# An attention and routed-FFN block on one core: projection reordered with two piece buffers, one norm chain for batches 1 to 3, ScalarE's attention loop written out

## The chip, the cores and the metric

The kernel runs on one core of a Trainium2 chip (trn2). The metric is the device time of one execution in microseconds (us). Three runs of the kernel before gave 987.53, 987.48 and 982.73 us, median 987.48; one more execution was profiled and took 985.52 us. Five engines work side by side and meet at semaphores: TensorE (PE in the profile), VectorE (DVE), ScalarE (ACT), GpSimd (POOL) and SyncE (SP), which issues the transfers.

## The reference, cut to what matters

Four sequences of 1024 tokens with 128 features go through a pre-norm attention of 16 heads (head size 8) with rotary tables, and then through a pre-norm feed-forward layer of eight experts of which each token takes the best-scored one.

```python
x = x + attn(layernorm(x), Wq, Wk, Wv, Wo)      # x: (4, 1024, 128)
x = x + ffn(layernorm(x), wr, br, w1, b1, w2, b2)

def attn(x, Wq, Wk, Wv, Wo):                    # B, S, D = 4, 1024, 128; H = 16
    q, k, v = (x @ Wq.T), (x @ Wk.T), (x @ Wv.T)
    q = q * cos - roll(q, 1) * sin              # k likewise, per head
    scores = einsum('bhqd,bhkd->bhqk', q, k) / sqrt(8)
    ctx = einsum('bhqk,bhkd->bhqd', softmax(scores), v)
    return ctx @ Wo.T
```

## The kernel before, in words

The program is written by hand, engine by engine: each engine has its own instruction list, and semaphores order them. A block ends with a barrier of all engines. There are four blocks one after the other: projection (`project_inputs`), attention (`attend`), `route` and `expert_ffn`. The change touches the first two.

**Projection.** It works on one batch of 1024 tokens (`S`), eight tiles of 128 rows (`TILES`), at a time, four times (`B`). For a batch, in this order:
- VectorE normalises. `row_norms` (L150 to L181) takes statistics and aggregates of the eight tiles, adds epsilon (L170), waits for ScalarE's square root (L337), and makes `rstd` in four small steps (L173 to L179). Then eight `tensor_scalar` write the normalised rows `xn` (L304).
- TensorE transposes the rows into `tp_ps` (L370); ScalarE copies them to `xn_t` (L343); TensorE multiplies them by the query and key weights (L377) and the value weights (L383).
- Queries and keys are float32 and leave as three bfloat16 pieces whose sum is the float32 value (`qk_pieces`). VectorE multiplies by the rope table (`qk_rot`, L312) and casts the first piece (L316). GpSimd subtracts it (`qk_rest`, L279), ScalarE casts the second piece from the rest (L354), GpSimd subtracts again and writes the third (L283). All of it once for q and once for k.
- ScalarE copies the values into `v_stage` (L351), eight small copies, before its second pieces.
- SyncE sends q, k (L251) and the values (L255) to DRAM (`q_parts`, `k_parts`, `v_ones`). After batch 1 it issues the twelve loads of attention's first max stacks (`load_max_stacks`, L141 and L147), then batches 2 and 3.

The order around the change is set by these lists and by three waits: VectorE casts a first piece only when the pieces of the batch before have left (`parts_out`), ScalarE writes `v_stage` only when the values of the batch before have left (`v_out`), and VectorE writes `qk_rot` only when GpSimd has made the rests of the batch before (`rest_done`). Batches 1 and 2 are a hardware loop (`Fori`) on VectorE and ScalarE, 1 to 3 on TensorE and GpSimd, 2 and 3 on SyncE.

**Attention.** Sixteen iterations (`NIT`), one for four heads of one batch. In each, TensorE makes 64 score tiles (L619), 16 steps of products with the values (L630), and the 32 pairs of score tiles whose row maxima VectorE takes for the next iteration (L600, L538). ScalarE takes the exponential of each score tile (L574), four to a step, and copies the context out twice (L564). Before the first iteration VectorE takes 32 maxima and nothing else can go on. On ScalarE iterations 0 and 15 are written out and 1 to 14 are seven passes of a loop over pairs; so they are on TensorE.

```python
            iteration(0, 0, first=True)
            with act.Fori(0, NIT // 2 - 1) as pair:
                iteration(2 * pair + 1, 1)
                iteration(2 * pair + 2, 0)
            iteration(NIT - 1, 1)
```

## Time and profile before

| what | us |
|---|---|
| median of three runs | 987.48 |
| lowest and highest of them | 982.73, 987.53 |
| the profiled execution | 985.52 |
| its span, first to last instruction | 983.7 |
| busy: PE, DVE, ACT, POOL | 889.5, 766.6, 635.3, 152.0 |
| projection | 0 to 77.7 |
| attention | 77.7 to about 784 |
| routing and experts | from there to 983.7 |

The profile is one execution. A row of its timeline gives the start in us from the span's start, the time that the row covers, the engine, the line in the kernel, the operation, what it writes and reads, how many instructions the row merges, and in brackets how long the engine stood idle before it and what released it. "PEld" is TensorE's weight load, "SPq" is SyncE's queue: its time is the issue of a transfer and not the transfer. Where an instruction waits for a port after it has started, its own duration is longer.

### The profile page before, as it was taken

To read this page: it belongs to the slowest core of one execution; us is meant where nothing else is said; L and a number is where in the kernel's file an instruction comes from. 1 tells how busy PE (TensorE), PEld (TensorE's weight loads), DVE (VectorE), ACT (ScalarE), POOL (GpSimd) and SP (SyncE) were. 2 spreads that over 40 slices of the span, in tenths; PEclk is the share of its full clock that TensorE was granted. 3 is DMA by queue.
4 is the path that set the end of the run, shared out by engine and by line. 5 is a ranking of instruction groups with operands and counts; after the bars stand their busy time and mean duration, and the time that the engine had idled before them with its cause. 6 is when DMAs were issued, how large, how long until landed. Compare 5 with 4: busy or idle time off the path is not lost. (4 is left out here: it accounts for less than half of the span.)

```text
span 983.7 us, 20111 instructions
## 1 busy us (share of the span) xinstructions
PE 889.5 (90%) x5618; PEld 314.9 (32%) x5619; DVE 766.6 (78%) x1095; ACT 635.3 (65%) x1211; POOL 152.0 (15%) x272
## 2 busy tenths in 40 slices
PE   4634799999999999999999999999999789987996
PEld 2310121222222222222222222222221178866986
DVE  6928799999999999989999999899993057753654
ACT  2230288888888888888888888888888711103442
POOL 4551000000000000000000000000000013432554
PEclk9765599999999999999999999999999979997999
DMA  4455141423414233241432414234153074336773
GB/s 118 175 163 187 45 131 37 118 72 94 109 50 135 59 94 103 61 140 46 108 86 78 125 46 124 68 88 114 49 140 114 22 222 171 109 87 184 233 209 90
DMA packets 60825, 108.32 MB, mean 110 GB/s; under 512 B 19962, under 2 KB 35581, under 8 KB 54672
## 3 DMA queue, kind: packets, MB, share of 16 engines
q1 hardware_dynamic: 51808, 90.75, 32.0%
q10 hardware_dynamic: 6192, 10.75, 3.9%
q0 software_dynamic: 2784, 6.32, 1.8%
q8 instruction: 20, 0.33, 0.1%
q14 instruction: 21, 0.17, 0.1%
HBM read 82.47 MB, written 25.78 MB: 110 GB/s over the span
## 5 line engine op out<-in xcount | busy, mean ns | idle before, releaser
L538 DVE TENSOR_REDUCE neg_max<-m_ps 128x1 f32<-128x1024 f32 x512 | 601.8, 1219 | 60.3 <-PE m_ps L600 59.1
L574 ACT ACTIVATE probs<-s_ps 128x512 f32<-128x512 f32 x1024 | 553.9, 597 | 138.1 <-PE s_ps L619 133.5
L619 PE MATMUL s_ps<-exp_q,exp_k 75*128 75x512 bf16 x1024 | 311.7, 386 | 3.6 <-ACT probs L574 3.6
L630 PE MATMUL o_ps<-probs,v_sb 128*9 128x512 f32 x2048 | 268.6, 596 | 0.9 <-ACT probs L574 0.7
L600 PE MATMUL m_ps<-max_k,max_q 56*128 56x512 bf16 x1024 | 171.5, 399 | 31.7 <-DVE neg_max L538 16.3
L619 PEld LDWEIGHTS s_ps<-exp_q,exp_k 75*128 75x128 bf16 x1024 | 60.3, 97 | 291.5 <-ACT probs L574 289.3
L600 PEld LDWEIGHTS m_ps<-max_k,max_q 56*128 56x128 bf16 x1024 | 48.7, 93 | 182.7 <-issue 116.4
L513 POOL TENSOR_TENSOR neg_pieces<-neg_t,zero_row 128x32 bf16<-128x32 f32 x32 | 8.0, 251 | 632.8 <-DVE neg_t L544 632.8
L630 PEld LDWEIGHTS o_ps<-probs,v_sb 128*9 128x9 f32 x2048 | 30.5, 88 | 106.3 <-ACT probs L574 89.7
L1174 DVE TENSOR_TENSOR pre<-h_ps,b_sb 128x512 f32<-128x512 f32 x39 | 27.0, 692 | 40.2 <-PE h_ps L1236 36.0
L1254 PE MATMUL y_ps<-w_sb,hid 128*128 x312 | 44.2, 285 | 1.7 <-DVE final L1188 0.8
L1236 PE MATMUL h_ps<-x_t,up 128*128 128x128 f32 x312 | 43.5, 284 | 0.8 <-ACT x_t L1212 0.7
L1021 PE MATMUL warm_ps<-before_sb 128*128 128x256 bf16 x346 | 42.9, 279 | 0.0
L1157 POOL DMA_INDIRECT out<-final,row_in x39 | 38.9, 998 | 20.6 <-POOL gate_pool L1154 19.2
L1212 ACT COPY x_t<-xt_ps 128x128 f32<-128x128 f32 x39 | 10.4, 266 | 48.1 <-PE xt_ps L1247 47.5
L1254 PEld LDWEIGHTS y_ps<-w_sb,hid 128*128 128x128 f32 x312 | 38.4, 194 | 5.2 <-issue 4.4
L1236 PEld LDWEIGHTS h_ps<-x_t,up 128*128 128x128 f32 x312 | 39.6, 199 | 1.7 <-ACT x_t L1212 1.4
L1219 ACT ACTIVATE hid<-pre 128x512 f32<-128x512 f32 x39 | 24.6, 630 | 22.3 <-DVE pre L1174 18.2
L377 PE MATMUL qk_ps<-xn_t,wqk_sb 128*128 128x512 f32 x32 | 21.0, 816 | 18.5 <-ACT xn_t L343 18.5
L1021 PEld LDWEIGHTS warm_ps<-before_sb 128*128 128x128 bf16 x346 | 34.8, 101 | 4.3
L797 POOL DMA_INDIRECT sorted_rows<-rows,slot x32 | 31.1, 971 | 9.0 <-issue 8.1
L810 DVE CAST before_sb<-before_f 128x256 bf16<-128x256 f32 x1 | 0.3, 295 | 37.9 <-PEq L399 37.9
(117 smaller groups left out, 428.0 us busy)
## 6 DMA issues: line engine op xcount, KB each, us to landing
max_q<-q_parts SPq DMA_DIRECT2D x68, 192.0 KB
max_k<-k_parts SPq DMA_DIRECT2D x68, 192.0 KB
up<-w ACTq DMA_DIRECT2D x39, 256.0 KB, 3.2
exp_q<-q_parts SPq DMA_DIRECT2D x48, 192.0 KB
exp_k<-k_parts SPq DMA_DIRECT2D x48, 192.0 KB
ctx_raw<-ctx_sb SPq DMA_DIRECT2D x32, 256.0 KB, 2.2
raw<-ctx_raw SPq DMA_DIRECT2D x8, 1024.0 KB, 6.3
row_in<-sorted_rows SPq DMA_DIRECT2D x39, 128.5 KB
```

Of the source, the lines that this page charges most:

```text
L538: nc.vector.tensor_reduce(neg_max[:, hf, col:col + 1], m_ps[u % 2][:], mybir.AxisListType.XY, ALU.max, negate=True).then_inc(m_free, 1)
L574: nc.scalar.activation(probs[t % 2][:, j, :], s_ps[s_bank(par, n)][:], ACT.Exp, scale=QK_SCALE).then_inc(exp_done, 1)
L600: last = nc.tensor.matmul(m_ps[u % 2][:, kh, :], max_q[par][rows, j, qc * P:(qc + 1) * P], max_k[par][rows, j, kh * HALF:(kh + 1) * HALF], ...
L619: nc.tensor.matmul(s_ps[s_bank(par, n)][:], exp_k[par][0:SCORE_ROWS, j, kc * P:(kc + 1) * P], exp_q[par][0:SCORE_ROWS, j, hf * HALF:(hf + ...
L630: last = nc.tensor.matmul(o_ps[j * QUAD:j * QUAD + VW, :], v_sb[par][:, kc, j, :], probs[t % 2][:, j, :], start=(kc == 0), stop=(kc == TIL ...
L797: nc.gpsimd.indirect_dma_start(sorted_rows, bass.IndirectOffsetOnAxis(ap=slot[h][:, c:c + 1], axis=0), rows[k][:, c, :], None).then_inc(se ...
L1021: nc.tensor.matmul(warm_ps[:, 0:2 * P], before_sb[:, 1, :], warm, start=True, stop=True)
L1157: nc.gpsimd.indirect_dma_start(out, bass.IndirectOffsetOnAxis(ap=token, axis=0), final[p][:], None, bounds_check=B * S - 1, oob_is_err=Fal ...
L1174: nc.vector.tensor_tensor(pre[p % 2][:], h_ps[p % 2][:], b1_sb[:, bass.ds(e, 1), :].rearrange("p o c -> p (o c)").unsqueeze(2).to_broadcas ...
L1219: nc.scalar.activation(hid[p % 2][:], pre[p % 2][:], ACT.Gelu).then_inc(hid_ready, 1)
L1236: last = nc.tensor.matmul(h_ps[p % 2][:, f, :], up[p][:, f * P:(f + 1) * P], x_t[p][:], start=True, stop=True)
L1254: last = nc.tensor.matmul(y_ps[q % 2][:, 0:D], hid[q % 2][:, f, :], w2_sb[:, bass.ds(e, 1), f, :].rearrange("p o d -> p (o d)"), start=(f ...
```

## The change

- **Pieces.** `qk_pieces` becomes two buffers that batches take in turn, with a semaphore each for q and k (four `parts_out`). A batch's first piece waits for the batch two before it to have left.
- **Norms.** Statistics, `mv` and `rstd` are kept for all 32 tiles. VectorE runs one chain for batch 0 and one for the 24 tiles of batches 1 to 3, both before its first product with the rope table. The rows of batch b + 1 are written (eight `tensor_scalar`) behind the two products of batch b.
- **First piece.** ScalarE casts it, not VectorE. ScalarE's order in a batch is now: first piece of q, value copies, first piece of k, copy of the next batch's turned rows, second pieces of q and k.
- **Table.** A square root of one unused column makes ScalarE load its table at the start.
- **TensorE** transposes batch b + 1 behind the values of batch b, and its queries and keys wait for the product with the rope table of q and of k apart.
- **SyncE** sends a batch's values ahead of its q and k.
- **Loops.** All engines' projection loops are written out, and ScalarE's attention loop.

The diff, cut:

```diff
@@ project_inputs, sync: def batch(b)
+                sp.wait_ge(v_copied, (b + 1) * TILES)
+                sp.dma_start(v_ones[b * NG:(b + 1) * NG].rearrange("g p f -> p g f"),
+                             v_stage[:].rearrange("p g c f -> p g (c f)")).then_inc(v_out, 16)
                 for t, parts in enumerate((q_parts, k_parts)):
...
-                sp.wait_ge(v_copied, (b + 1) * TILES)
-                sp.dma_start(v_ones[bass.ds(b * NG, NG)].rearrange("g p f -> p g f"),
-                             v_stage[:].rearrange("p g c f -> p g (c f)")).then_inc(v_out, 16)
+                    sp.dma_start(parts[:, b * NG:(b + 1) * NG].rearrange("a g c j s -> (g c j) a s"),
+                                 qk_pieces[b % 2][:, :, t, :]).then_inc(parts_out[2 * (b % 2) + t], PARTS)
@@ vector
-            def norm(b):
-
-                dve.wait_ge(xt_done, b)
-                row_norms(nc.vector, norm_step, b * NORM_STEPS, var_ready, sqrt_done, b,
-                          x_all[:, bass.ds(b * TILES, TILES), :], stats, mv, rstd[:, :], norm_tmp[:, :], gate[:, :])
+            def norm(n):
+
+                part = parts_of_x[n]
+                row_norms(nc.vector, norm_step, n * NORM_STEPS, var_ready, sqrt_done, n,
+                          x_all[:, part, :], stats[:, part, :], mv[:, part, :], rstd[:, part], norm_tmp[:, part], gate[:, :])
+
+            def rows_of(b):
+                if b > 0:
+                    dve.wait_ge(xt_done, b)
                 for c in range(TILES):
...
-                    nc.vector.tensor_copy(qk_pieces[:, 0, t, :], qk_rot[:, t, :]).then_inc(piece0_done, 1)
...
             norm(0)
+            rows_of(0)
...
             norm(1)
...
-            batch(0)
-            with dve.Fori(1, B - 1) as b:
-                norm(b + 1)
+            for b in range(B):
                 batch(b)
-            batch(B - 1)
+                if b + 1 < B:
+                    rows_of(b + 1)
@@ scalar
+            def first_piece(b, t):
+                act.wait_ge(rot_done, 2 * b + t + 1)
+                if b >= 2:
+
+                    act.wait_ge(parts_out[2 * (b % 2) + t], b // 2 * PARTS)
+                nc.scalar.copy(qk_pieces[b % 2][:, 0, t, :], qk_rot[:, t, :]).then_inc(piece0_done, 1)
...
+            nc.scalar.activation(root[:], v_stage[:, 0, 0, HD:VW], ACT.Sqrt)
             square_root(0)
-            batch(0)
-            with act.Fori(1, B - 1) as b:
-                batch(b)
-            batch(B - 1, last=True)
+            turned(0)
+            square_root(1)
+            for b in range(B):
+                first_piece(b, 0)
+                values(b)
+                first_piece(b, 1)
+                if b + 1 < B:
+                    turned(b + 1)
+                second_piece(b, 0)
+                second_piece(b, 1)
@@ attend, scalar
             iteration(0, 0, first=True)
-            with act.Fori(0, NIT // 2 - 1) as pair:
-                iteration(2 * pair + 1, 1)
-                iteration(2 * pair + 2, 0)
-            iteration(NIT - 1, 1)
+            for i in range(1, NIT):
+                iteration(i, i % 2)
```

How the instructions move, at three places. Each row is a line, an operation, what it writes and reads, its shape, and the semaphores that it waits for.

ScalarE, one batch of the projection. Before, this is its loop (batches 1 and 2):

```order
L343 COPY xn_t<-tp_ps 128x1024 [waits v_done,xt_done]
L336 REGISTER_ALU
L337 ACTIVATE norm_tmp<-mv 128x8 [waits var_ready]
L348 REGISTER_ALU [waits v_done]
L351 COPY v_stage<-v_ps 128x4x4x8 [waits v_out]
L351 COPY v_stage<-v_ps 128x4x4x8 x7
L353 ISA
L354 CAST qk_pieces<-qk_rest 128x1024 [waits rest_done]
L353 REGISTER_ALU
L354 CAST qk_pieces<-qk_rest 128x1024 [waits rest_done]
L358 REGISTER_ALU
L358 COMPARE_AND_BRANCH
```

With the change, this is batch 1:

```order
L358 CAST qk_pieces<-qk_rot 128x1024 [waits rot_done]
L351 COPY v_stage<-v_ps 128x4x4x8 [waits v_out,v_done]
L351 COPY v_stage<-v_ps 128x4x4x8 x7
L358 CAST qk_pieces<-qk_rot 128x1024 [waits rot_done]
L343 COPY xn_t<-tp_ps 128x1024 [waits v_done,xt_done]
L362 CAST qk_pieces<-qk_rest 128x1024 [waits rest_done] x2
```

The value copies stood behind the turned rows of the same batch; now they stand between two new casts of the first pieces (L358), and the turned rows (L343) are those of the next batch.

VectorE, from the end of the second norm chain. Before:

```order
L179 SCALAR_TENSOR_TENSOR rstd<-norm_tmp,rstd 128x8 [waits norm_step]
L304 TENSOR_SCALAR xn<-x_all,mv,rstd 128x128 [waits norm_step]
L304 TENSOR_SCALAR xn<-x_all,mv,rstd 128x128 x7
L312 TENSOR_TENSOR qk_rot<-qk_ps,rope_sb 128x1024 [waits rest_done,q_done,weights_in]
L316 CAST qk_pieces<-qk_rot 128x1024 [waits q_parts_out,rot_done]
L312 TENSOR_TENSOR qk_rot<-qk_ps,rope_sb 128x1024 [waits rest_done,k_done]
L316 CAST qk_pieces<-qk_rot 128x1024 [waits k_parts_out,rot_done]
```

With the change:

```order
L179 SCALAR_TENSOR_TENSOR rstd<-norm_tmp,rstd 128x24 [waits norm_step]
L316 TENSOR_TENSOR qk_rot<-qk_ps,rope_sb 128x1024 [waits q_done,rest_done,weights_in,norm_step]
L316 TENSOR_TENSOR qk_rot<-qk_ps,rope_sb 128x1024 [waits rest_done,k_done]
L308 TENSOR_SCALAR xn<-x_all,mv,rstd 128x128 [waits xt_done]
L308 TENSOR_SCALAR xn<-x_all,mv,rstd 128x128 x7
L316 TENSOR_TENSOR qk_rot<-qk_ps,rope_sb 128x1024 [waits rest_done,q_done]
L316 TENSOR_TENSOR qk_rot<-qk_ps,rope_sb 128x1024 [waits rest_done,k_done]
```

The row writes (L304, now L308) stood ahead of batch 0's products and now stand between the products of batches 0 and 1; the casts (L316 before) are gone from this engine. (L316 now is the product with the rope table.)

SyncE, behind the last of the twelve max loads. Before:

```order
L141 DMA max_k<-k_parts 8x4096
L265 UNCONDITIONAL_BRANCH
L265 ISA
L251 ISA [waits piece2_done,piece1_done,piece0_done]
L251 DMA q_parts<-qk_pieces 128x3x1024
L248 REGISTER_ALU
L251 DMA k_parts<-qk_pieces 128x3x1024 [waits piece2_done,piece1_done,piece0_done]
L254 ISA
L255 ISA [waits v_copied]
L255 DMA v_ones<-v_stage 128x4x288
```

With the change:

```order
L141 DMA max_k<-k_parts 8x4096
L250 DMA v_ones<-v_stage 128x4x288 [waits v_copied]
L256 DMA q_parts<-qk_pieces 128x3x1024 [waits piece2_done,piece1_done,piece0_done]
L256 DMA k_parts<-qk_pieces 128x3x1024 [waits piece2_done,piece1_done,piece0_done]
L250 DMA v_ones<-v_stage 128x4x288 [waits v_copied]
```

Batch 2's values were the third transfer behind the loads and are now the first.

## Rows read from the trace of the kernel before

**Rows 1.** Stretch table: per engine busy us (instructions), clock, DMA share, GB/s.
```profile
core 0: us, PE busy (x) PEld busy (x) DVE busy (x) ACT busy (x) POOL busy (x), PEclk, DMA share, GB/s
...
323.90:365.80 41.90, 41.89 (x257) 8.62 (x256) 38.04 (x35) 35.42 (x67) 1.99 (x8) 1.00 0.32 90
```

**Rows 2.** Timeline of ScalarE in attention: start, us, instructions, [idle before <-released by].
```profile
132.69 2.16 ACT L574 ACTIVATE probs<-s_ps 128x512 f32<-128x512 f32 x4 [0.43 <-PE s_ps L619]
...
159.27 0.58 ACT L564 COPY ctx_sb<-o_ps 128x512 f32<-128x512 f32 x1
...
201.22 0.58 ACT L564 COPY ctx_sb<-o_ps 128x512 f32<-128x512 f32 x1
...
216.54 2.20 ACT L574 ACTIVATE probs<-s_ps 128x512 f32<-128x512 f32 x4 [0.43 <-PE s_ps L619]
...
243.13 0.58 ACT L564 COPY ctx_sb<-o_ps 128x512 f32<-128x512 f32 x1
```

**Rows 3.** Timeline, 0 to 22 us; then what the view of x_all says.
```profile
8.29 1.28 ACT L337 ACT_TABLE_LOAD   x1 [8.15 <-DVE mv L170]
...
13.50 1.65 DVE L162 BATCH_NORM_STATS2 stats<-x_all 128x6 f32<-128x128 f32 x8
...
15.29 0.54 DVE L167 BATCH_NORM_AGGREGATE mv<-stats 128x2 f32<-128x6 f32 x7
...
17.16 2.15 DVE L304 TENSOR_SCALAR xn<-x_all,mv,rstd 128x128 f32<-128x128 f32 x8
...
21.31 2.12 POOL L279 TENSOR_TENSOR qk_rest<-qk_rot,qk_pieces 128x1024 f32<-128x1024 f32 x1 [13.14 <-issue]
...
L237 SPq DMA_DIRECT2D x_all<-x x4: 434/520/2280, 0.7 to 4.9; - x4
...
DMA to landing us min/median/max: 3.8/6.3/8.0
```

**Rows 4.** Timeline, batches 1 and 2 of the projection.
```profile
35.61 1.45 ACT L351 COPY v_stage<-v_ps 128x128 f32<-128x128 f32 x8 [7.07 <-DMA v_ones<-v_stage]
...
37.15 1.04 ACT L354 CAST qk_pieces<-qk_rest 128x1024 bf16<-128x1024 f32 x1
...
40.85 1.01 ACT L343 COPY xn_t<-tp_ps 128x1024 f32<-128x1024 f32 x1
...
41.98 5.23 PE L377 MATMUL qk_ps<-xn_t,wqk_sb 128*128 128x512 f32 x8 [5.78 <-ACT xn_t L343]
...
47.05 1.95 PE L383 MATMUL v_ps<-wv_sb,xn_t 128*128 128x128 f32 x16
```

**Rows 5.** Timeline, VectorE beside GpSimd, 22 to 31 us.
```profile
22.33 1.66 DVE L316 CAST qk_pieces<-qk_rot 128x1024 bf16<-128x1024 f32 x1
...
26.14 4.21 POOL L283 TENSOR_TENSOR qk_pieces<-qk_rest,qk_pieces 128x1024 bf16<-128x1024 f32 x2
...
26.26 2.03 DVE L170 TENSOR_SCALAR mv<-mv 128x8 f32<-128x8 f32 x1
```

**Rows 6.** Timeline, transfers and the last batch.
```profile
44.11 0.37 SPq L251 DMA_DIRECT2D k_parts<-qk_pieces  x1
...
45.15 1.06 SPq L141 DMA_DIRECT2D max_q<-q_parts  x1
...
65.98 0.69 DVE L316 CAST qk_pieces<-qk_rot 128x1024 bf16<-128x1024 f32 x1 [5.56 <-DMA q_parts<-qk_pieces]
...
69.41 1.45 ACT L351 COPY v_stage<-v_ps 128x128 f32<-128x128 f32 x8 [13.88 <-DMA v_ones<-v_stage]
...
76.22 0.37 SPq L251 DMA_DIRECT2D k_parts<-qk_pieces  x1
...
77.73 1.04 PE L600 MATMUL m_ps<-max_k,max_q 56*128 56x512 bf16 x4 [15.07 <-PEq L186]
```

**Rows 7.** Timeline, the start of attention's scores.
```profile
105.37 0.26 SPq L451 DMA_DIRECT2D exp_q<-shift_rows  x1
...
113.30 3.37 PE L619 MATMUL s_ps<-exp_q,exp_k 75*128 75x512 bf16 x7
```

**Rows 8.** The page, DMA queues: packets, MB, share of 16 engines.
```profile
q14 instruction: 21, 0.17, 0.1%
```

More of the change, by code:

```diff
@@ L207, in project_inputs @@
         qk_rest = sb("qk_rest", [P, 2, S])
-        qk_pieces, v_stage = leaving
+        qk_pieces, v_stage = leaving[0:2], leaving[2]
+        root = sb("root", [P, 1])
         tp_ps = ps("tp_ps", [P, S])
@@ L264, in _ @@
             load_max_stacks(sp, q_parts, k_parts, 0, max_q[0], max_k[0], max_in0)
-            with sp.Fori(2, B) as b:
+            for b in range(2, B):
                 batch(b)
@@ L273, in batch @@
             def batch(b):
+                pieces = qk_pieces[b % 2]
                 for t in range(2):
@@ L278, in batch @@
                     pool.wait_ge(piece2_done, 2 * b)
[L279 removed]
+                    nc.gpsimd.tensor_tensor(qk_rest[:, t, :], qk_rot[:, t, :], pieces[:, 0, t, :],
                                             ALU.subtract).then_inc(rest_done, 1)
@@ L291, in _ @@
                 pool.wait_ge(shift_ones, n + 1)
-            batch(0)
-            with pool.Fori(1, B) as b:
+            for b in range(B):
                 batch(b)
@@ L336, in square_root, with turned @@
                 act.wait_ge(var_ready, b + 1)
-                nc.scalar.activation(norm_tmp[:], mv[:, :, 1], ACT.Sqrt).then_inc(sqrt_done, 1)
-            def batch(b, last=False):
+                part = parts_of_x[b]
+                nc.scalar.activation(norm_tmp[:, part], mv[:, part, 1], ACT.Sqrt).then_inc(sqrt_done, 1)
+            def turned(b):
                 act.wait_ge(xt_done, b + 1)
@@ L343, in batch, with values @@
                 nc.scalar.copy(xn_t[:], tp_ps[:]).then_inc(xt_copied, 1)
-                if not last:
-                    square_root(b + 1)
+            def values(b):
                 act.wait_ge(v_done, b + 1)
@@ L351, in batch, with second_piece @@
                     nc.scalar.copy(dst, v_ps[:, c, :].rearrange("p (g j w) -> p g j w", g=NG, w=HD)).then_inc(v_copied, 1)
[L352 to L360 removed]
+            def first_piece(b, t):
[3 more added lines that the diff above has]
+                nc.scalar.copy(qk_pieces[b % 2][:, 0, t, :], qk_rot[:, t, :]).then_inc(piece0_done, 1)
+            def second_piece(b, t):
+                act.wait_ge(rest_done, 2 * b + t + 1)
+                nc.scalar.copy(qk_pieces[b % 2][:, 1, t, :], qk_rest[:, t, :]).then_inc(piece1_done, 1)
+            nc.scalar.activation(root[:], v_stage[:, 0, 0, HD:VW], ACT.Sqrt)
+            square_root(0)
+            turned(0)
+            square_root(1)
+            for b in range(B):
+                first_piece(b, 0)
[5 more added lines that the diff above has]
+                second_piece(b, 1)
         @block.tensor
@@ L364, in _, with turn @@
             pe.wait_ge(weights_in, 16 * 5)
-            def batch(b):
-                pe.wait_ge(xt_copied, b)
+            def turn(b):
+                if b > 0:
+                    pe.wait_ge(xt_copied, b)
                 for c in range(TILES):
@@ L379, in batch, with values @@
                     last.then_inc(done, 1)
-                pe.wait_ge(v_copied, b * TILES)
+            def values(b):
+                if b > 0:
+                    pe.wait_ge(v_copied, b * TILES)
                 for c in range(TILES):
@@ L384, in batch @@
                 last.then_inc(v_done, 1)
-            batch(0)
-            with pe.Fori(1, B) as b:
-                batch(b)
+            turn(0)
+            for b in range(B):
+                queries_keys(b)
+                values(b)
+                if b + 1 < B:
+                    turn(b + 1)
 def attend(nc, max_q, max_k, exp_q, exp_k, v_sb, max_in, exp_in, parts_out, v_out, q_parts, k_parts, v_ones, shift_rows,
@@ L457, in _ @@
             for out in parts_out:
-                sp.wait_ge(out, PARTS * B)
+                sp.wait_ge(out, PARTS * B // 2)
             sp.wait_ge(v_out, 16 * B)
```

33 lines of the change are left out of this document (14 added, 19 removed).

## Prediction

> **What bounds the kernel now.** I read the stretch table first, then ScalarE's timeline, then the timeline of the first 80 us, because the change touches one loop of the long attention stage and all of the short projection stage.
>
> Attention starts at 77.7 us and runs to about 784 us as sixteen equal iterations. In one of them TensorE's matmul side is busy 41.89 us of 41.90, at the full granted clock of 1.00, VectorE 38.04 and ScalarE 35.42 [rows 1]. ScalarE's rows say the same from its side: after every four exponentials it stands still for 0.43 us until TensorE delivers the next scores [rows 2]. So TensorE sets the pace there and ScalarE has slack.
>
> The projection is different. No engine is busy throughout; it is a relay between VectorE, TensorE, ScalarE and GpSimd, one batch at a time, and its end (TensorE's first matmul of attention at 77.73 [rows 6]) moves everything behind it one for one. After that row nothing is gained or lost by transfers: the last transfer that the first scores need is issued at 105.37 and the scores start at 113.30, when VectorE's 32 maxima are through [rows 7]. The last batch of the projection waits for transfers: VectorE 5.56 us for batch 2's queries to leave, ScalarE 13.88 us for batch 2's values to leave [rows 6]. Those stood behind the twelve loads of the max stacks, whose first is issued at 45.15.
>
> **The change, part by part.** Times below are on the profile's own scale; I write T for the issue of batch 1's k_parts, 44.11 now [rows 6], since the twelve loads go out right behind it.
>
> *ScalarE's attention loop written out: nothing.* Iteration 0 was already written out before; its group of four exponentials waits 0.43 us for TensorE, as one inside the loop does. From the first context copy of iteration 1 to that of iteration 2 (one pass of the loop) are 41.95 us, and from 2 to 3, over the jump back, 41.91 [rows 2]. What ScalarE saves in register instructions lies under TensorE's work.
>
> *The square root's table load ahead of time.* It takes 1.28 us on VectorE's path to batch 0's rows [rows 3]. It buys nothing: the next norm chain now covers batches 1 to 3 and waits for the last x load, issued at 4.9 and landing after up to 8.0, so at 12.9 [rows 3]. Before, that chain started at 13.50. Start: 0.6 us earlier.
>
> *One chain for 24 tiles instead of 8.* Today it takes 17.16 - 13.50 = 3.66 us. Sixteen further tiles cost 16 x 1.65/8 = 3.3 us of statistics and 16 x 0.54/7 = 1.2 of aggregates [rows 3]: about 8.1 us in all, so batch 0's first product with the rope table starts at 21.0 instead of behind the second rows at 17.16 + 2.15 = 19.3, 1.7 late. The two later chains disappear from VectorE, with the stalls in them: 2.03 us for one 8-column add that ran beside GpSimd [rows 5].
>
> *The first cast moves to ScalarE.* 1.04 us there [rows 4] for 0.69 [rows 6], or 1.66 when GpSimd was in the way [rows 5]. GpSimd's first subtraction starts at 21.0 + 1.22 + 1.04 + 0.15 = 23.4 instead of 21.31 [rows 3].
>
> *VectorE's eight row writes (xn) now stand beside GpSimd's work.* This is the step that decides. In the rows of before they ran with GpSimd idle: 2.15 us for eight [rows 3]. What happens beside GpSimd is shown by two other rows: a cast of 0.69 took 1.66 and a tiny tensor_scalar took 2.03, both ending when GpSimd's subtraction ended; and the tiny one got in although GpSimd's second subtraction of the pair followed without a gap (two in 4.21 us) [rows 5]. I read that as taking turns. The Trainium skill's "SBUF — State Buffer", section "Who interferes with whom", says that whichever starts first gets the shared port pair for the whole instruction and the other fully blocks; the trace agrees with the blocking, and a lock that is held per instruction is what taking turns would need.
> For batch 0: GpSimd's first rest runs 23.4 to 25.5. ScalarE copies the values (1.45) and casts k (1.04) [rows 4], so the second rest runs 25.9 to 28.0. Of the eight writes one or two get in before; the other seven run behind it, 7 x 0.27 = 1.9 us, to 29.9. GpSimd's next step needs ScalarE's second piece, which in ScalarE's new order stands behind the copy of the turned rows, which waits for these writes. So GpSimd is idle meanwhile. Turned rows copied: 29.9 + 0.2 + 1.01 = 31.1.
>
> *Batch 1 from there.* Queries and keys 5.23, values 1.95 on TensorE, then on ScalarE the value copies 1.45 and the k cast 1.04 [rows 4], then GpSimd 2.12 and 4.21 [rows 3, 5], with 0.4 of handovers: 31.1 + 16.4 = 47.5. T moves from 44.11 to about 47.5, 3.4 us later. The two piece buffers take away no wait up to here, as no batch before the last waited for its pieces to leave.
>
> *The last batch.* What ends its wait changes. The pieces are double buffered, so VectorE's 5.56 us goes. The value stage still is single, and ScalarE's order puts the value copies ahead of the k cast: so everything behind waits for batch 2's v_ones, which stands directly behind the twelve loads. When does it land? Before, the first transfer behind the loads released VectorE at 65.98, 21.9 after T. Now batch 1's v_ones is no longer between T and the loads and the values are 576 KB where the queries are 768, so less: I bound it by T + 19.5 and T + 21.5 and take T + 19.8. Then value copies 1.45, k cast 1.04, rest 2.12, two last pieces 4.21, handovers 0.3, and issue and block end 0.9 (k_parts now is the last transfer issued; before, v_ones followed it, and it was 1.5 from k_parts at 76.22 to 77.73 [rows 6]): 10.0 us. The projection ends at T + 29.8; before it was T + 33.6. So 3.8 us are gained behind T and 3.4 are lost before it: 77.3 instead of 77.73.
>
> *The sum.* The profiled execution took 985.5 us (983.7 of span, 1.8 around it). 985.5 - 0.4 = 985.1, and I forecast 985.0; handovers that I rounded can shift it by a microsecond either way. That execution lies 2.0 below the median of the runs, 987.48, which spread from 982.73 to 987.53: half a per cent, 4.9 us, is what a measurement can tell from no change.
>
> **The rivals.**
> 1. *The eight row writes run through.* They start at about 23.4, as the k product ends, just when GpSimd's first subtraction comes. If VectorE keeps its turn for all eight, GpSimd loses 2 us once and then runs without pause: 25.4 + 4 x 2.1 = 33.8 for batch 0 and, with 2 for the next writes, 44.2 for batch 1. T is unmoved, the projection ends at 74.0, and the time is 981.8. For it: eight writes follow each other every 0.27 us with no gap [rows 3]. Against it: the one small instruction that got between two of GpSimd's [rows 5].
> 2. *Slower: T decides, and comes later still.* The place is GpSimd's turn against the row writes in batch 1 as well as in batch 0. If the writes for batch 2 are held as those for batch 1, another 2 us go, T is 49.5 or more, and the end 79.3 to 80: 987.1 to 988. It is slower than before from T = 47.9 on, as T + 29.8 then passes 77.73. My own T is only 0.4 below that.
> 3. *The values don't stand behind the loads.* If v_ones lands soon after its issue, the end is two batches of 10.8 behind T and a little: 47.5 + 21.6 + 0.9 = 70.0, giving 977.8. Against it: 5.56 and 13.88 us of waits for exactly such transfers.
> 4. *Fetching the written-out code stalls ScalarE.* The queue "q14 instruction" moved 0.17 MB in 21 pieces that took 0.1% of 16 engines' span, an estimated 0.75 us each [rows 8]. One such stall in each of 15 iterations of new code is 11 us, or 5 where the slack of 0.43 swallows part: some 8 us between them, and 993. The straight iteration 0 speaks against it.
> 5. *The loop's jumps did cost.* The Trainium skill's "Runtime: NRT & Kernel Launch", section "Instruction fetch mechanics", says that a taken branch out of the prefetched pages stalls the fetch, which is why full unrolling is preferred. As a mechanism of this kernel: six jumps back in seven passes, at the 0.75 us of a fetched piece [rows 8], are 4.5 us that would come back, and 980.5. The equal 41.95 and 41.91 of rows 2 say that the jumps cost nothing.
>
> **How the numbers follow.** Forecast 0.47, rival 1 0.26, rival 2 0.12, rival 3 0.07, rival 4 0.05, rival 5 0.03. The range 979.5 to 989.0 holds the forecast, rivals 1, 2 and 5 with the bounds of T and of the landing; rivals 3 and 4 and some spread are left out. Faster by over 0.5%: rival 3, and the part of rivals 1 and 5 where the landing comes early and the spread helps, 0.26. Slower by over 0.5%: rival 4 and a little of rival 2, 0.07. Within: 0.67.
>
> **What would show it.** Attention iterations still 41.9 us, with 0.43 of idle before each fourth exponential (else 4 or 5). Row writes that last far over 0.34 us and end with a subtraction of GpSimd, and a copy of the turned rows at about 30 (forecast) or 26.5 (rival 1). The k_parts issue of batch 1 at 47.5 against 44. ScalarE idle some 10 us before its last value copies, released by v_ones at T + 19.8; a landing soon after issue means rival 3. TensorE's first maxima at 77.3. I am wrong if that start lies more than 3.5 us from there, or if time moves behind it.

## The result, and the profile after

The changed kernel takes 988.63 us, median of 20 runs (983.88 to 992.21), where the kernel before takes 986.12 on the same chips (20 runs, 982.43 to 987.63): a ratio of 1.0028, 95% interval 1.0017 to 1.0039. That is 2.5 us slower, inside the 0.5% that I took as the bound of no change, but beyond the interval of the measurement, and on the other side of my forecast of 0.4 us faster. It lies inside my range, for reasons that were not in my sum. The profiled execution took 986.58 us with a span of 984.8; before it was 985.52 and 983.7.

I read the after trace in the order in which the prediction had put its steps. First the relay of the projection, timeline, 13 to 32 us:

```profile
13.32 4.53 DVE L162 BATCH_NORM_STATS2 stats<-x_all 128x6 f32<-128x128 f32 x23
...
21.07 2.36 DVE L316 TENSOR_TENSOR qk_rot<-qk_ps,rope_sb 128x1024 f32<-128x1024 f32 x2
...
23.34 5.88 DVE L308 TENSOR_SCALAR xn<-x_all,mv,rstd 128x128 f32<-128x128 f32 x8
23.52 4.34 POOL L281 TENSOR_TENSOR qk_rest<-qk_rot,qk_pieces 128x1024 f32<-128x1024 f32 x2 [15.34 <-issue]
...
29.79 1.01 ACT L343 COPY xn_t<-tp_ps 128x1024 f32<-128x1024 f32 x1 [4.13 <-PE tp_ps L385]
...
31.82 4.21 POOL L285 TENSOR_TENSOR qk_pieces<-qk_rest,qk_pieces 128x1024 bf16<-128x1024 f32 x2 [3.97 <-ACT qk_pieces L362]
```

The chain for 24 tiles ends at 21.07. The eight row writes take 5.88 us where eight took 2.15 with GpSimd idle [rows 3], and they end behind the pair of GpSimd's subtractions, not before it. One by one they show the turns: the second write took 2.15 us and the third 2.27, each until one of the two subtractions had ended, and the last five then followed every 0.26 us to 29.22. What waits for them is a chain of four: TensorE's transposes, ScalarE's copy of the turned rows at 29.79, ScalarE's second pieces behind that copy, and GpSimd, idle 3.97 us until the second piece is there.

The same timeline, from the issue of batch 1's k_parts to the end of the projection:

```profile
47.81 0.37 SPq L256 DMA_DIRECT2D k_parts<-qk_pieces  x1
...
56.25 0.42 SPq L250 DMA_DIRECT2D v_ones<-v_stage  x1
...
67.82 1.46 ACT L351 COPY v_stage<-v_ps 128x128 f32<-128x128 f32 x8 [5.76 <-DMA v_ones<-v_stage]
...
76.65 0.37 SPq L256 DMA_DIRECT2D k_parts<-qk_pieces  x1
...
77.47 1.04 PE L621 MATMUL m_ps<-max_k,max_q 56*128 56x512 bf16 x4 [14.25 <-PEq L186]
```

T is 47.81 instead of 44.11, the values that were issued at 56.25 release ScalarE at 67.8, and attention starts at 77.47 instead of 77.73 [rows 6]. So the projection is 0.26 us shorter.

The time is lost behind it. ScalarE's context copies at the same place of four iterations read 160.97, 203.03, 245.03 and 287.02: 42.06 and then 42.00 apart, where they were 41.95 and 41.91 [rows 2]. VectorE's rows at the turn of an iteration, with TensorE's max products, show where, timeline of 205 to 208 us; the transpose (L567) is the last instruction of VectorE's loop, and the max behind it is the first of the next pass:

```profile
205.27 0.62 PE L621 MATMUL m_ps<-max_k,max_q 56*128 56x512 bf16 x4
205.47 0.21 DVE L567 STREAM_TRANSPOSE neg_t<-neg_max 128x32 f32<-128x32 f32 x1
...
205.97 4.69 DVE L561 TENSOR_REDUCE neg_max<-m_ps 128x1 f32<-128x1024 f32 x4 [0.28 <-PE m_ps L621]
...
207.87 0.90 PE L621 MATMUL m_ps<-max_k,max_q 56*128 56x512 bf16 x4
```

The same rows of the kernel before:

```profile
203.45 0.61 PE L600 MATMUL m_ps<-max_k,max_q 56*128 56x512 bf16 x4
...
203.66 0.21 DVE L544 STREAM_TRANSPOSE neg_t<-neg_max 128x32 f32<-128x32 f32 x1
...
204.05 4.79 DVE L538 TENSOR_REDUCE neg_max<-m_ps 128x1 f32<-128x1024 f32 x4 [0.19 <-PE m_ps L600]
...
206.05 0.80 PE L600 MATMUL m_ps<-max_k,max_q 56*128 56x512 bf16 x4
```

VectorE stands still between transpose and next max for 0.29 us (205.47 + 0.21 to 205.97), against 0.18 before (203.66 + 0.21 to 204.05). Nothing it waits for is late: between the record of the loop's compare-and-branch and the next record are 238 ns, median of 15 passes, against 141. TensorE, whose max products need the accumulator memory (PSUM) that VectorE frees, then takes 0.90 us for four where it took 0.80, and 0.62 elsewhere. No single matmul is longer, each record lasts 0.39 us. The wait stands between the second and the third of the four: the second pair starts 0.51 us behind the first (207.87 and 208.38), before it was 0.41 (206.05 and 206.47), and elsewhere it is 0.23. A record of 0.39 us covers most of such a step, so the stretch table counts most of the wait as busy time. One iteration of the change (columns as in [rows 1]):

```profile
205.00:247.00 42.00, 41.88 (x258) 8.53 (x256) 38.00 (x35) 35.45 (x67) 2.00 (x8) 1.00 0.33 91
```

Of the 42.00 us 41.88 are busy, and before it was 41.89 of 41.90 [rows 1], although TensorE waited there too.

The third difference is TensorE's clock at the start of attention. Stretches from the first scores to the moment at which the granted clock comes up to 1.00, before and after (columns as in [rows 1]):

```profile
113.30:120.20 6.90, 6.90 (x23) 1.08 (x21) 2.03 (x4) 4.62 (x9) 0.99 (x4) 0.50 0.04 5
```

And after:

```profile
113.03:124.40 11.37, 11.37 (x39) 1.60 (x37) 4.23 (x5) 6.58 (x13) 1.00 (x4) 0.50 0.18 46
```

TensorE is busy throughout, at 0.50 of the clock (1.2 GHz), 4.5 us longer than before, and 39 matmuls took 11.37 us. Cutting both traces at the first scores, at the first and at the last context copy gives the whole difference of the two profiled executions. That is 1.1 us, and not the 2.5 of the medians, because the profiled execution of the change is itself 2 us under its median:

| stage | before | after | difference |
|---|---|---|---|
| start to first scores | 113.30 | 113.03 | -0.27 |
| first scores to first context copy | 25.10 | 27.08 | +1.98 |
| first to last context copy (15 iterations) | 645.00 | 646.30 | +1.30 |
| last context copy to the end | 200.27 | 198.37 | -1.90 |
| span | 983.7 | 984.8 | +1.1 |

### The profile page after: what moved, and what is told of

Read it like the earlier page. It is cut to its first block and busy times, and to the rows that moved or that the text cites. A ratio compares the mean times of both kernels' runs of the same rounds, so it can differ in the third digit from the quotient of the medians.

```text
span 984.8 us, 19043 instructions
## 1 busy us (share of the span) xinstructions
PE 897.8 (91%) x5618; PEld 315.5 (32%) x5619; DVE 756.4 (77%) x1073; ACT 642.9 (65%) x1218; POOL 152.4 (15%) x272
## 5 line engine op out<-in xcount | busy, mean ns | idle before, releaser
L395 PE MATMUL qk_ps<-xn_t,wqk_sb 128*128 128x512 f32 x32 | 23.2, 891 | 4.4 <-ACT xn_t L343 4.4
```

## The experiments

Four questions: what the written-out loop of ScalarE does, what makes VectorE's jump longer, which of the projection's waits are worth anything, and whether the late clock belongs to the change. Times are medians, each against runs of the kernel before on the same chip (984.97, 986.45 and 986.04 us in the three comparisons).

### ScalarE's attention loop put back (a_act_loop)

```diff
-            for i in range(1, NIT):
-                iteration(i, i % 2)
+            with act.Fori(0, NIT // 2 - 1) as pair:
+                iteration(2 * pair + 1, 1)
+                iteration(2 * pair + 2, 0)
+            iteration(NIT - 1, 1)
```

> The changed kernel with ScalarE's attention loop put back as a loop. In the profile of the changed kernel an attention iteration takes 42.00 us, before it took 41.90; the 0.10 sits in the group of four exponentials behind VectorE's jump back (2.88 against 2.78 us). Theory 1 (VectorE's jump takes longer, because its loop now lies at another place in its code): this edit does not touch VectorE's code, iterations stay at 42.00 and the time is that of the changed kernel. Rival (ScalarE's written-out code costs it, by its fetches or by its pace): iterations go back to 41.90 and some 1.4 us come back.

Measured: 1002.16 us, ratio 1.0189 (1.0139 to 1.0239). Neither theory had that. The page's row of the instruction queue (pieces, MB, share):

```profile
q14 instruction: 51, 0.42, 0.1%
```

ScalarE's timeline at the first jump back:

```profile
241.57 0.60 ACT L597 ACTIVATE probs<-s_ps 128x512 f32<-128x512 f32 x1 [0.43 <-PE s_ps L642]
244.37 2.07 ACT L597 ACTIVATE probs<-s_ps 128x512 f32<-128x512 f32 x4 [2.20 <-PE o_ps L653]
246.30 0.62 ACT L587 COPY ctx_sb<-o_ps 128x512 f32<-128x512 f32 x1
```

ScalarE is idle for 2.20 us at the jump. The page of the profile puts this down to TensorE, but between the record of the compare-and-branch and the next one lie 2.36 us, median of seven, where the kernel before has 0.20. The instruction queue fetched 51 pieces instead of 21 [rows 8], five for each of the six jumps back. From the first to the last context copy are 659.89 us instead of the change's 646.30. TensorE has nothing to do meanwhile, and its granted clock falls to 0.50 for some microseconds after the jump in two of the passes. The loop's code is that of the kernel before; what differs is how much code stands ahead of it, seventeen instructions more.

### The kernel before, its loop moved by seventeen instructions (b_act_pad17)

```diff
+            for _ in range(17):
+                act.sem_inc(pad_sem, 1)
             iteration(0, 0, first=True)
```

> The kernel before with seventeen empty semaphore increments on ScalarE ahead of its attention loop; nothing else. They move the loop by as many instructions as the reordered projection moved it in the run with ScalarE's loop put back. Theory (where the loop's code lies decides): the jump back takes some 2.4 us instead of 0.20, instruction fetches return in every pass (some five of 8 KB), an iteration pair is 2.3 us longer, seven passes cost about 14 to 16 us, so some 1.6 per cent above before: 1000 us. Rival (the reordered projection or the two piece buffers make it, by what they leave behind): same as before, 985 us, pair of iterations 83.8 us.

Measured: 999.17 us, ratio 1.0115 (1.0077 to 1.0153). The same picture without any of the change. The queue fetched 51 pieces here too, and ScalarE's timeline at the first jump back reads:

```profile
242.19 0.60 ACT L575 ACTIVATE probs<-s_ps 128x512 f32<-128x512 f32 x1 [0.43 <-PE s_ps L622]
245.04 2.06 ACT L575 ACTIVATE probs<-s_ps 128x512 f32<-128x512 f32 x4 [2.25 <-PE o_ps L633]
```

The gap at the branch is 2.47 us. From the first to the last context copy the trace shows 660.31 us instead of 645.00. Place alone costs 15.3 us in this profile, and 12.7 between the medians (four runs here).

### The changed kernel, its loop moved by 128 instructions (a_loop_pad111)

The loop put back as in the first experiment, and increments ahead of it for the rest of 128 (17 + 111):

```diff
+            for _ in range(111):
+                act.sem_inc(pad_sem, 1)
```

> The change with ScalarE's attention loop put back (1002.2 us as measured, jump back 2.36 us), and 111 empty semaphore increments ahead of it, so that the loop lies 128 instructions further than in the kernel before instead of 17. Theory (place modulo 128 instructions decides): jump back about 0.2 us, no fetches in the passes, iterations 42.00 us, total as the change, 986 to 990. Rival (any longer code ahead of the loop, or the reordered projection, costs it): 1000 to 1004, jump back 2.4 us.

Measured: 988.55 us, ratio 1.0019 (1.0002 to 1.0037). The gap at the branch is 0.21 us and the queue, on its page, fetched 22 pieces:

```profile
q14 instruction: 22, 0.18, 0.1%
```

More code ahead of the loop is harmless at one place and costs 1.2 to 1.9% over the kernel before at another; 128 instructions further the jump is as it was. A fetched piece is 8 KB (0.42 MB in 51). The Trainium skill's "Runtime: NRT & Kernel Launch", section "Instruction fetch mechanics", counts 256 instructions to 16 KiB and has refills of that size. The pieces of this queue were half as large, and the measurement decides; by the page's count 128 instructions are one such piece, an estimate. The three runs agree with a price that depends on the place within a piece, but only the places 0, 17 and 128 were tried. Which instructions of the loop are fetched again, I did not resolve.

### The kernel before with ScalarE's loop written out (b_act_out)

```diff
-            with act.Fori(0, NIT // 2 - 1) as pair:
-                iteration(2 * pair + 1, 1)
-                iteration(2 * pair + 2, 0)
-            iteration(NIT - 1, 1)
+            for i in range(1, NIT):
+                iteration(i, i % 2)
```

> The kernel before with ScalarE's attention loop alone written out. Theory: nothing, 983 to 988 us with iterations of 41.90 us, because where the loop lay in the kernel before its jumps cost nothing. Rival (straight code is itself worth something, or costs fetches): 2 us or more to either side, seen in iterations that are not 41.90.

Measured: 984.88 us, ratio 0.9983 (0.9966 to 0.9999). First to last context copy 645.01 us against 645.00, with 28 fetched pieces instead of 21. The 1.6 us between the medians stand in none of its iterations. The written-out loop costs nothing and brings nothing there that the trace shows. In the changed kernel it is what avoids some 14 us.

### One VectorE instruction ahead of VectorE's loop (a_pad1)

```diff
+            for k in range(1):
+                nc.vector.memset(pad_sb[:, k:k + 1], 0.0)
```

> The changed kernel with one more tiny memset on VectorE ahead of its attention loop, which does nothing but move the loop's code by one instruction: 160 instructions stand ahead of the loop instead of 159 (before: 176). Theory 1a (the jump's length depends on where the loop starts, in steps of four instructions): the gap between VectorE's compare-and-branch and its next register instruction goes from 0.24 back to 0.15 us, iterations take 41.90, and the time falls by 1.4 us against the changed kernel. Rival (something else in the changed kernel holds VectorE or TensorE there): 42.00 as in the changed kernel.

Measured: 987.12 us, ratio 1.0028 (1.0013 to 1.0042). The gap stays 238 ns, first to last context copy 646.43. That the place within a group of four instructions decides is ruled out, by the next run too: 240 and 260 are both whole fours, and their gaps differ. (The 159, 160 and 176 of the expectation are another count than the 240, 241 and 260 used from here on. Those count the instructions that the trace has ahead of the loop's first compare-and-branch, the first pass included and the body of a loop in the projection once.)

### Twenty VectorE instructions ahead of it (a_dve_pad20)

The same edit with `range(20)`, since 260 instructions stood ahead of the jump of VectorE's loop before and 240 do now.

> The change with twenty tiny VectorE memsets ahead of VectorE's attention loop, which bring the loop to the place in VectorE's code (260 instructions ahead of it) where it lay before. Theory (place): the gap of VectorE's jump back falls from 238 to about 141 ns, an iteration from 42.00 to 41.90 us, some 1.4 us less than the change, 986 to 987 against 988.6. Rival (what the shorter loop code of the projection or the other engines do decides): 238 ns and 42.00 us stay.

Measured: 986.45 us, ratio 1.0011 (0.9992 to 1.0029). The gap is 141 ns again, and the rows are those of the kernel before, of the 0.80 us in TensorE's row too:

```profile
205.65 0.21 DVE L568 STREAM_TRANSPOSE neg_t<-neg_max 128x32 f32<-128x32 f32 x1
206.05 4.79 DVE L562 TENSOR_REDUCE neg_max<-m_ps 128x1 f32<-128x1024 f32 x4 [0.19 <-PE m_ps L624]
...
208.05 0.80 PE L624 MATMUL m_ps<-max_k,max_q 56*128 56x512 bf16 x4
```

First to last context copy: 645.01. So the 1.3 us are the place of VectorE's loop in VectorE's own code, which the removed norm chains and casts had moved. It is not a fetch: in a_loop_pad111 queue q14 fetched nothing between 228 and 753 us, and VectorE's jumps took 238 ns there all the same. What it is about the place stays open.

### VectorE's attention loop written out, in the changed kernel and in the one before (a_dve_out, b_dve_out)

```diff
-            with dve.Fori(1, NIT) as m:
+            for m in range(1, NIT):
```

> The changed kernel with VectorE's attention loop written out as well. Theory 1: VectorE's jump goes with all of its 0.3 us, the group of four exponentials that takes 2.88 us takes 2.59 as its neighbours do, iterations take 41.7 and the time falls by 15 x 0.29 = 4.3 us against the changed kernel, 1.5 to 2 below the kernel before. Rival (the transpose of the maxima alone makes that group long, not the jump): 42.0 stays.

> The kernel before with VectorE's attention loop alone written out. Theory (TensorE's last maxima of an iteration wait for VectorE behind its jump, also where the jump takes only 141 ns): 0.15 us less in each of 14 iterations, iterations of 41.75 us, 2.1 us faster than before. Rival (only the longer jump of the change could be won back; written out code costs fetches): iterations 41.90 and the time of before.

Measured: 982.93 us, ratio 0.9979 (0.9956 to 1.0001), in the changed kernel, and 984.22, ratio 0.9980 (0.9958 to 1.0002), in the one before. Both intervals reach to 1, so the gain is read from the traces: first to last context copy are 642.92 and 642.98 us, 3.4 less than in the change and 2.0 less than before. The jump goes altogether, and with it TensorE's wait. Rows of the changed kernel with this edit:

```profile
205.13 0.21 DVE L567 STREAM_TRANSPOSE neg_t<-neg_max 128x32 f32<-128x32 f32 x1
205.35 2.35 DVE L561 TENSOR_REDUCE neg_max<-m_ps 128x1 f32<-128x1024 f32 x2
...
207.52 0.63 PE L621 MATMUL m_ps<-max_k,max_q 56*128 56x512 bf16 x4
```

The four max products are down from 0.90 us to 0.63. So in the kernel before, too, VectorE's jump cost 2.0 us in its fourteen jumps back, with no row that is called a wait.

### Two value stages (a_v_two)

`v_stage` becomes two buffers, with a semaphore each, as the change does for the pieces:

```diff
@@ scalar: def values(b)
-                act.wait_ge(v_out, b * 16)
+                if b >= 2:
+                    act.wait_ge(v_out[b % 2], b // 2 * 16)
...
-                    dst = v_stage[:, :, c, :]
+                    dst = v_stage[b % 2][:, :, c, :]
```

> The changed kernel with two value stages in turn, so that ScalarE's value copies of batch 3 wait for batch 1's values and not for batch 2's. My prediction's step: everything behind T waits for v_ones behind the twelve loads. If so, ScalarE's 5.76 us of waiting goes, GpSimd's chain ends the projection, and attention starts at about 71.5 instead of 77.47, 6 us less in all. Rival (another wait takes its place, the pieces of batch 1 or TensorE's clock): less than 3 us.

Measured: 984.66 us, ratio 1.0001 (0.9977 to 1.0025), so no gain over the kernel before, and 2.5 us under the change with one memset more on the same chip (a_pad1, 987.12). By the medians the gain has the rival's size, under 3 us; by the trace the theory's mechanism holds: the wait of 5.76 us for v_ones is gone and attention starts at 73.30 instead of 77.47. That is later than I had expected, since T itself went to 48.33 and the last batch then is the relay of the engines. The ten runs fall into two groups, 978.6 to 982.8 us at a mean granted clock of 0.947 to 0.951 and 986.5 to 988.6 at 0.941 to 0.943, so TensorE's clock covers up part of the gain in half of them.

### The row writes one batch earlier (a_rows_early)

```diff
             norm(1)
+            rows_of(1)
...
                 batch(b)
-                if b + 1 < B:
-                    rows_of(b + 1)
+                if b + 2 < B:
+                    rows_of(b + 2)
```

> The change with the row writes of batch b + 1 moved ahead of batch b's two products with the rope table, so that they stand beside TensorE's matmuls and not beside GpSimd. Theory (GpSimd's turn against the row writes made it idle 3.97 us in batch 0 and some again in batch 1): the row writes take 0.27 us each, no idle of 3.97 us, issue of batch 1's k_parts at 44 to 46 instead of 47.81, projection end 73.5 to 75.5 instead of 77.47, total 3 us under the change. Rival (transfers behind the max loads set the end anyway, or the rows delay the first product by their 2.1 us): k_parts at 47 or more and no gain.

Measured: 985.24 us, ratio 0.9983 (0.9963 to 1.0003); the unaltered change took 989.47 beside it. k_parts of batch 1 goes out at 45.71, attention starts at 74.74, 2.7 us earlier, of the 4.2 us between the two medians. Rows of the timeline:

```profile
25.24 9.53 DVE L308 TENSOR_SCALAR xn<-x_all,mv,rstd 128x128 f32<-128x128 f32 x8
25.43 4.33 POOL L281 TENSOR_TENSOR qk_rest<-qk_rot,qk_pieces 128x1024 f32<-128x1024 f32 x2 [17.26 <-issue]
27.39 1.09 ACT L344 COPY xn_t<-tp_ps 128x1024 f32<-128x1024 f32 x1
28.53 5.59 PE L396 MATMUL qk_ps<-xn_t,wqk_sb 128*128 128x512 f32 x8 [5.08 <-ACT xn_t L344]
29.72 4.20 POOL L285 TENSOR_TENSOR qk_pieces<-qk_rest,qk_pieces 128x1024 bf16<-128x1024 f32 x2
...
34.70 2.35 DVE L316 TENSOR_TENSOR qk_rot<-qk_ps,rope_sb 128x1024 f32<-128x1024 f32 x2
...
37.07 4.40 POOL L281 TENSOR_TENSOR qk_rest<-qk_rot,qk_pieces 128x1024 f32<-128x1024 f32 x2 [3.15 <-ACT qk_pieces L359]
```

GpSimd's idle time of 3.97 us is gone. The reason is only in part the one that I gave. Batch 1's rows are written with GpSimd idle, and TensorE starts batch 1's queries and keys at 28.53 instead of 30.85. But batch 2's rows still are written beside GpSimd, and slower than before, 9.53 us for eight. VectorE's product for batch 1's queries now stands behind them: TensorE had these ready at 32.31 and VectorE started at 34.70, so GpSimd is idle for 3.15 us one batch later, where it was 1.02 in the change. The net is 2.1 us at T.

### The three edits together (a_best)

> The change with three edits together: early row writes, two value stages, VectorE's attention loop written out. Theory (they act at different places and add up: 3 to 4, some 4, and 4 us): 975 to 979, iterations of 41.75 us, projection end at 69.5 to 72. Rival (the first two share one term, the landing of transfers behind the max loads, so that the second adds nothing): projection end at 73 to 74, 979 to 982.

Measured: 972.85 us, ratio 0.9859 (0.9833 to 0.9884): 1.4% faster than the kernel before, and 2 us under the range that I had expected. The timeline of the projection, of a span of 971.7 us:

```profile
25.80 9.53 DVE L309 TENSOR_SCALAR xn<-x_all,mv,rstd 128x128 f32<-128x128 f32 x8
...
69.52 1.04 PE L625 MATMUL m_ps<-max_k,max_q 56*128 56x512 bf16 x4 [9.68 <-PEq L186]
```

And the stretch from its first scores to full clock:

```profile
105.09:111.70 6.61, 6.61 (x23) 1.10 (x21) 1.88 (x3) 4.36 (x9) 0.99 (x4) 0.50 0.06 7
```

Against the profiled execution of the change, 7.94 us come from an earlier first score (105.09 for 113.03), 2.12 from the first iteration with its clock (24.96 for 27.08), 3.25 from fifteen iterations (643.05 for 646.30), and 0.2 are lost behind them: 13.1. Attention starts 7.95 us earlier where the first two edits alone brought 2.73 and 4.17, so they add up: each takes away a wait of its own.

### Is the late clock the change's own?

No edit: the change once more with runs (a_again), then before twice (b_same1, b_same2), the change (a_same1) and the one with twenty memsets (a_dve_same) for a further profile each.

> The change once more, unaltered, on the same chip as the next three and with a second profile. Theory (VectorE's jump costs 0.1 us in each of 14 iterations; TensorE's clock comes up at a moment of its own in the first iteration, in either kernel): 1.4 us over before and 0.3 gained ahead of attention, so 1.0 to 1.5 us slower in the median (ratio 1.001 to 1.0015), the jump's gap 238 ns again, and the first context copy of the first iteration between 138 and 140.5. Rival (the late clock belongs to the change): 2.5 us slower and the clock at full speed from about 124 again.

> The kernel before, unaltered, profiled once more. Theory (the moment at which TensorE's clock comes up in the first attention iteration scatters in every kernel): it lies 6.6 to 16 us behind the first scores, not always 6.9 as in the first profile; the first iteration and the stage behind attention move by 2 us or more with it. Rival (the late clock belongs to the change's projection): 6.9 us again, first context copy 25.1 us behind the first scores.

> The same as the run ahead of it, for a third profile of the kernel before. Theory: scatter, so one of the three differs from 6.9 us. Rival: 6.9 us in all three.

> The change, unaltered, profiled a third time. Two profiles showed the clock at full speed 11.4 and 11.7 us behind the first scores. Theory (scatter): some value of 6.6 to 16. Rival (it belongs to the change): 11 to 12 a third time.

> The change with twenty tiny VectorE memsets, profiled a second time (11.3 us the first time). Theory: scatter, 6.6 to 16. Rival: 11 to 12. The jump's gap stays 141 ns and the iteration 41.9 us in either case.

Measured: a_again 989.47 us, ratio 1.0035 (1.0018 to 1.0052), so the change is slower by 2.5 and 3.4 us in two comparisons. From the first scores to full clock, and to the first context copy:

| profile | full clock after, us | first context copy after, us | rest behind attention, us |
|---|---|---|---|
| before | 6.9 | 25.10 | 200.27 |
| b_same1 | 9.6 | 26.31 | 198.46 |
| b_same2 | 5.8 | 24.59 | 199.65 |
| b_act_out | 6.7 | 25.02 | 200.04 |
| b_act_pad17 | 11.8 | 27.26 | 198.63 |
| b_dve_out | 15.8 | 29.08 | 204.38 |
| after | 11.3 | 27.08 | 198.37 |
| a_again | 11.6 | 27.21 | 198.54 |
| a_same1 | 14.3 | 28.44 | 199.47 |
| a_dve_pad20, a_dve_same | 11.3, 10.8 | 27.08, 26.87 | 199.11, 196.45 |
| a_rows_early | 10.8 | 26.87 | 198.66 |
| a_pad1 | 10.9 | 26.87 | 198.60 |
| a_dve_out | 11.4 | 27.11 | 197.90 |
| a_act_loop | 11.0 | 26.93 | 198.67 |
| a_loop_pad111 | 14.4 | 28.45 | 198.12 |
| a_v_two | 6.7 | 24.99 | 196.65 |
| a_best | 6.6 | 24.96 | 198.56 |

The stretch of b_dve_out, which has the old projection:

```profile
112.91:128.70 15.79, 15.79 (x53) 2.12 (x53) 6.59 (x7) 8.44 (x17) 0.99 (x4) 0.50 0.27 66
```

The late clock does occur with the old projection, with starts of attention that differ from that of the kernel before by 0.4 us or less, so it is no property of the change alone. But nine profiles with the change's projection show 10.8 to 14.4 us, and of six with the old one four show 5.8 to 9.6, so it isn't plain scatter of equal size either. Both theories are half right, and what sets the moment stays open.

The mean granted clock of every timed execution parts the loss in two. It is 0.944 in the median of 33 executions of the change and 0.946 in 82 of the kernel before, and at one and the same clock the change still is slower:

| mean granted clock | change, median us (executions) | before, median us (executions) |
|---|---|---|
| 0.942 | 989.15 (5) | 987.57 (6) |
| 0.946 | 989.02 (7) | 986.71 (19) |
| 0.948 | 986.86 (6) | 984.69 (8) |

At one clock 1.6 to 2.3 us remain, somewhat more than the 1.45 of the longer jump less the 0.3 gained ahead of attention. The rest of the 2.5 to 3.4 goes with the clock.

Averaged over three profiles of each kernel, the change is 0.3 us ahead at the first scores, loses 2.2 in the first iteration and 1.45 in the other fifteen, and gets 0.7 back behind attention. That is 2.7 us slower, between the two measured differences.

## Why the prediction missed

*The table of square roots: right.* It is loaded at 0.72 us and the next chain starts at 13.11, with the last x.

*One chain for 24 tiles: right.* The first rope product starts at 21.07; I had 21.0.

*Row writes beside GpSimd: right.* They took turns; rival 1 is out (29.79 for the copy of the turned rows, against 29.9 + 0.2 = 30.1 expected and 26.5 in the rival). Within the step three writes got in and not one or two, and the handover to ScalarE's copy took 0.56 us and not 0.2. The Trainium skill's "SBUF — State Buffer", section "Who interferes with whom", calls the shared port pair an exclusive lock. The rows agree: a write that takes 0.27 us with GpSimd idle took 2.15 and 2.27 beside a subtraction, and eight took 5.88 us, or 9.53 where two more of GpSimd's instructions followed.

*T: right, 47.8 for 47.5, in part by luck.* Batch 1's queries and keys took 6.05 us on TensorE and not the 5.23 of my sum, and the turned rows had been 0.3 early. Rival 2 needed T past 47.9 and batch 2's row writes held as long as batch 1's; they took 2.98 us. The time did come out near the 988 of rival 2, but by nothing that rival 2 described.

*Values behind the max loads: right.* The trace has v_ones of batch 2 landed at 67.4, T + 19.6, for T + 19.8; rival 3 is out. But ScalarE stood idle for 5.76 us and not some 10: the relay needed 13.5 us from batch 1's k_parts to batch 2's (47.81 to 61.28), and I had taken 10.8. That cost nothing here, as the transfer came last all the same. It is why two value stages brought the start of attention to 73.30 and no earlier.

*End of the projection: right,* 77.47 for 77.3. The path through the projection was the one I had drawn, with sizes in it that were off as said, and it is worth 0.3 us where I said 0.4.

*"ScalarE's attention loop written out: nothing": right for ScalarE, but the sum behind it failed.* This is the step that was wrong: a term for attention's iterations that I put at nothing. I took attention as unchanged because its code was unchanged but for ScalarE's. The sum went 985.5 - 0.4 with no term for fifteen iterations, and they came out 1.3 us longer. Every engine's loop had moved in its own code; VectorE's jump then took 238 ns for 141. I had looked for the jumps' price in ScalarE's rows, whose jump lies under 0.43 us of slack, and not in VectorE's, whose jump TensorE does wait for. Rival 5 (jumps cost something) had part of the mechanism, on the wrong engine and with the wrong sign. I had read 41.89 us of 41.90 busy on TensorE as "TensorE sets the pace". It holds a wait of 0.2 us in each iteration between two max products (0.3 in the change), as their 0.80 us against 0.61 in the trace of before showed.

*Where a branch goes.* The Trainium skill's "Runtime: NRT & Kernel Launch", section "Instruction fetch mechanics", says that a taken branch whose target isn't in the prefetched window stalls the fetch. The runs agree at one place of the loop and not at another: 2.36 and 2.47 us at a jump that came with fetches, 0.20 and none seventeen instructions earlier. I had set it aside on the equal 41.95 and 41.91 us, which were true of that one place. So the trace of one build said nothing on the next, and the written-out loop, which I priced at nothing, was worth some 14 us to the changed kernel (1002.16 against 988.63, and 659.89 against 646.30 between the context copies).

*Rival 4, fetches of the straight code: out.* 28 pieces for 21, and no iteration of the kernel before with the loop written out is longer (645.01 for 645.00).

*The end of the projection "moves everything behind it one for one": wrong a second time, by the clock.* TensorE's clock came up 4.5 us later, +2.0 us in the profiled execution, and 2.2 on average of three. I had no term for that, and its cause stays open: not the change alone, yet more often late with it. My own sign of being wrong, "if time moves behind it", came true by both terms.

## What to carry to other kernels

When code ahead of a loop changes length, the loop's jump may change its price on that engine: compare the gap between the branch and the next instruction on each engine before and after, and write the loop out, or move it, where an engine that others wait for pays. A wait that is shorter than a matmul's record counts as busy, so look for merged rows of the same form that are longer at one place of the iteration. Moving a slow producer a turn earlier can pay though it gets slower: the early row writes took 9.53 us instead of 5.88, VectorE's next product then waited 2.4 us for them, and the relay still became shorter.

## What the runs showed of the hardware

- The same ScalarE loop cost 0.20 us per jump back or 2.4, by its place: 0 and 128 instructions were harmless, 17 was not. The stalls came with repeated fetches of 8 KB pieces, 51 in the span for 21 or 22, and cost 13.6 and 15.3 us between the context copies, over six jumps back.
- VectorE's jump back took 141 ns with 260 instructions ahead of it and 238 with 240 or 241, with no fetch. GpSimd's went from 107 to 181 ns with the change, and stayed there with the twenty memsets, whose iterations were those of before.
- The same kernel's TensorE clock came up 5.8 to 9.6 us (before) or 11.3 to 14.3 us (change) behind its first scores; the 25 us up to the first context copy then took up to 4 us more (24.59 to 28.44).
- Eight row writes of VectorE took 2.15 us with GpSimd idle, 5.88 beside two of its subtractions and 9.53 beside four of its instructions.
- A transfer of the 576 KB of values that was issued behind twelve max loads landed 11.2 us after its issue (56.25 to 67.4); batch 0's, issued at 24.74, had landed at 27.8.
